# A graph layer with masked attention and four experts: whole-row sums stored inside the expert stream, the overflow note kept in SBUF, probability copies in halves

## What was changed

The sums are stored with all 24 columns of A, in one piece for each partition, by a DMA issued in the last body of the message phase ahead of that body's own store; before, 20 of the 24 columns were stored after all bodies. The overflow note stays in SBUF over the phases, and GpSimd reduces it to a flag inside the message phase; before, it was stored and loaded again at two phase borders, and reduced in the general phase. The count of edges pauses in every tenth body instead of every ninth, the scan and the sums begin one body earlier, and the clamped share is added after the takes of the bodies at 8, 9 and 10 behind the start of the sums, instead of ahead of takes at 9 and 11. The copies of the transposed probabilities are made one PSUM bank at a time, with a signal for each half in both directions. In the last phase the early chunks are added over two turns fewer, so the last two late bodies have none.

```diff
 # attention phase
             def take_transposed(u):
-                act.wait_ge(s_pt, u + 1)
                 if u >= PTR:
                     act.wait_ge(s_pv, (u - PTR) // 4 + 1)
-                act.activation(pT[:, u % PTR, :], ps[:, T0:T0 + 2, :].rearrange("p b n -> p (b n)"), ACT.Copy).then_inc(s_pc, 1)
+                for half in range(2):
+                    act.wait_ge(s_pt, 2 * u + half + 1)
+                    act.activation(pT[:, u % PTR, half * 512:half * 512 + 512], ps[:, T0 + half, :], ACT.Copy).then_inc(s_pc, 1)
...
             def transposed(u):
                 pe.wait_ge(s_exp, u + 1)
-                if u:
-                    pe.wait_ge(s_pc, u)
                 for c in range(TN):
+                    if u and c % 4 == 0:
+                        pe.wait_ge(s_pc, 2 * u - 1 + c // 4)
                     last = pe.transpose(ps[:, T0 + c // 4, (c % 4) * P:(c % 4 + 1) * P], sc[:, u % SCR, c * P:(c + 1) * P], ident[:, :])
-                last.then_inc(s_pt, 1)
+                    if c % 4 == 3:
+                        last.then_inc(s_pt, 1)
...
 # message phase
-        COUNT, SCAN, HOTS = 3, 75, 80
+        COUNT, SCAN, HOTS = 3, 74, 79
...
-            if at < 0 or at % 9 == 8 or at >= NSEG * NE * 9 // 8:
+            if at < 0 or at % 10 == 9 or at - at // 10 >= NSEG * NE:
                 return None
-            return at - at // 9
+            return at - at // 10
...
                 sp.wait_ge(x.s_take, 2 * n + 2)
+                if n == HOTS + 12:
+                    sp.wait_ge(s_done, 1)
+                    sp.dma_start(d.sums, A[:, :, :]).then_inc(s_out, 16)
                 sp.dma_start(d.early[n // NE, :, n % NE, :, :], x.y[:, n % 2, :, :]).then_inc(s_stored[n % 2], 16)
...
-            sp.wait_ge(s_over, 17)
-            sp.dma_start(d.over, over[:, :]).then_inc(s_out, 16)
-            sp.wait_ge(s_done, 1)
-            sp.dma_start(d.sums, A[:, :, 0:20]).then_inc(s_out, 16)
-            sp.wait_ge(s_out, 32)
+            sp.wait_ge(s_out, 16)
...
+            pool.wait_ge(s_over, 1)
+            pool.partition_all_reduce(d.flag[:, :], over[:, :], P, bass.bass_isa.ReduceOp.max).then_inc(s_over, 1)
+            pool.wait_ge(s_over, 2)
...
-                if at == 9:
-                    add_clamped_maximum()
                 take(n, 0)
...
-                if at == 11:
+                take(n, 1)
+                if at == 8:
+                    add_clamped_maximum()
+                if at == 9:
                     add_clamped_messages()
-                take(n, 1)
+                    add_clamped_rows((0, 1))
+                if at == 10:
+                    add_clamped_rows((2, 3))
+                    dve.sem_inc(s_done, 1)
...
 # general phase
-            sp.dma_start(over[:, :], d.over).then_inc(s_in, 16)
-            sp.wait_ge(s_flag, 1)
             overflow = sp.value_load(flag[0:1, 0:1], min_val=0, max_val=1)
...
-            pool.wait_ge(s_in, 16)
-            pool.partition_all_reduce(flag[:, :], over[:, :], P, bass.bass_isa.ReduceOp.max).then_inc(s_flag, 1)
-            pool.wait_ge(s_flag, 1)
...
 # last phase
-            turns = LATE - AHEAD
-            return range(EARLY * max(i - AHEAD, 0) // turns, EARLY * max(i + 1 - AHEAD, 0) // turns)
+            turns = LATE - AHEAD - 2
+            return range(EARLY * min(max(i - AHEAD, 0), turns) // turns, EARLY * min(max(i + 1 - AHEAD, 0), turns) // turns)
...
-    d.sums = scratch("sums_scratch", (P, P, 20))
+    d.sums = scratch("sums_scratch", (P, P, TROW))
```

More of the change, by code:

```diff
@@ L126, in attention_phase @@
         heads = sb("heads", [P, P], I32)
-        left, over = sb("left", [P, 2]), sb("a_over", [P, 1])
+        left, over = sb("left", [P, 2]), d.over
         pcol = sb("pcol", [P, 1])
@@ L279, in _ @@
             sp.dma_start(d.slots, spare[:, 0:SLOTS]).then_inc(s_kept, 16)
-            sp.dma_start(d.over, over[:, :]).then_inc(s_kept, 16)
-            sp.wait_ge(s_kept, 32)
+            sp.wait_ge(s_kept, 16)
         @block.gpsimd
@@ L470, in mask_and_maximum @@
                 if u >= SCR:
-                    dve.wait_ge(s_pt, u - SCR + 1)
+                    dve.wait_ge(s_pt, 2 * (u - SCR) + 2)
                 at = 2 * (u % 2)
@@ L743, in weighted_values @@
                 b = R // TN
-                pe.wait_ge(s_pc, 4 * q + 4)
+                pe.wait_ge(s_pc, 8 * q + 8)
                 if q % 16 == 0:
@@ L960, in message_phase @@
         HOT = P * HC
-        assert BLOCKS == 3 * NE and HOTS + 12 == BODIES
+        assert BLOCKS == 3 * NE and HOTS + 13 == BODIES
         G = sb("m_G", [P, SLOTS, TROW])
@@ L967, in message_phase @@
         adt, crow = sb("m_adt", [P, P, 4]), sb("m_crow", [P, TROW])
-        left, over = sb("m_left", [P, 2]), sb("m_over", [P, 1])
+        left, over = sb("m_left", [P, 2]), d.over
         dummy, dummy2 = sb("m_dummy", [P, 2]), sb("m_dummy2", [P, 4])
@@ L1031, in _ @@
             x.load_b2(sp, d)
-            sp.dma_start(over[:, :], d.over).then_inc(s_over, 16)
             x.load_expert(sp, d, 2)
@@ L1125, in beside @@
                         take_sums(4 * at + g)
-                if n == HOTS + 10 and f == 3:
+                if n == HOTS + 9 and f == 3:
                     act.wait_ge(s_last, 1)
@@ L1317, in take_counts @@
                 link(dve.tensor_scalar(left[:, 1:2], left[:, 0:1], 0.0, None, ALU.is_gt))
-                dve.wait_ge(s_over, 16)
                 dve.tensor_tensor(over[:, :], over[:, :], left[:, 1:2], ALU.max).then_inc(s_over, 1)
@@ L1383, in add_clamped_messages, with add_clamped_rows @@
                 link(dve.tensor_tensor(l, l, ad, ALU.add))
-                for hd in range(4):
+            def add_clamped_rows(heads):
+                ad = adt[:, :, :]
+                for hd in heads:
                     acc = A[:, :, 4 * hd:4 * hd + 4]
@@ L1388, in add_clamped_messages @@
                     link(dve.tensor_tensor(acc, acc, en, ALU.add))
-                dve.sem_inc(s_done, 1)
             for n in range(BODIES):
@@ L1439, in sem @@
             return ctx.enter_context(nc.semaphore(name))
-        over, flag = sb("g_over", [P, 1]), sb("g_flag", [P, 1], I32)
+        flag = d.flag
         ident, low = sb("g_ident", [P, P]), sb("g_low", [P, P])
@@ L1459, in general_phase @@
         ps = ctx.enter_context(nc.psum_tensor("g_ps", [P, 3, 512], F32))
-        s_in, s_setup, s_flag, s_v, s_pre, s_exp, s_init, s_stored = (
-            sem("g_s_" + n) for n in ("in", "setup", "flag", "v", "pre", "exp", "init", "stored"))
+        s_in, s_setup, s_v, s_pre, s_exp, s_init, s_stored = (
+            sem("g_s_" + n) for n in ("in", "setup", "v", "pre", "exp", "init", "stored"))
         s_e, s_next, s_idx, s_g, s_row, s_vv, s_sum, s_new, s_xx, s_yy, s_pool = (
@@ L1491, in _ @@
                 sp.wait_ge(s_back, 16)
-                sp.dma_start(d.sums, state[:, :, 0:20]).then_inc(s_out, 16)
+                sp.dma_start(d.sums, state[:, :, 0:TROW]).then_inc(s_out, 16)
                 sp.wait_ge(s_out, 16)
@@ L1530, in _ @@
         def _(act):
-            act.wait_ge(s_flag, 1)
             overflow = act.value_load(flag[0:1, 0:1], min_val=0, max_val=1)
@@ L1541, in _ @@
         def _(pe):
-            pe.wait_ge(s_flag, 1)
             overflow = pe.value_load(flag[0:1, 0:1], min_val=0, max_val=1)
@@ L1557, in _ @@
         def _(dve):
-            dve.wait_ge(s_flag, 1)
             overflow = dve.value_load(flag[0:1, 0:1], min_val=0, max_val=1)
@@ L1562, in _ @@
                 dve.wait_ge(s_setup, 5)
-                dve.wait_ge(s_in, 48)
+                dve.wait_ge(s_in, 32)
                 link(dve.memset(cnt[:, :], 0.0))
@@ L1653, in expert_phase @@
         gpar = sb("gpar", [P, 3, GC])
-        sums = sb("sums", [P, P, 20])
+        sums = sb("sums", [P, P, TROW])
         agg, sq = sb("agg", [P, P, GC]), sb("sq", [P, P, GC])
@@ L1863, in build @@
     d.slots = scratch("slots_scratch", (P, SLOTS))
-    d.over = scratch("over_scratch", (P, 1))
-    d.sums = scratch("sums_scratch", (P, P, 20))
+    d.sums = scratch("sums_scratch", (P, P, TROW))
     d.state = scratch("state_scratch", (M, ROW))
@@ L1868, in build @@
     d.scrap = scratch("scrap_scratch", (P, 32))
-    attention_phase(nc, d, 16)
     with ExitStack() as ctx:
+        d.over = ctx.enter_context(nc.sbuf_tensor("over", [P, 1], F32))
+        d.flag = ctx.enter_context(nc.sbuf_tensor("flag", [P, 1], I32))
+        attention_phase(nc, d, 16)
         x = Experts(nc, ctx)
```

## The computation

```
# attention over 16 graphs of 1024 nodes (8 heads of 32), masked by adj
h = layernorm(x); Q, K, V = h @ Wq.T + bq, h @ Wk.T + bk, h @ Wv.T + bv
attn = softmax(where(adj == 0, -inf, Q K^T / sqrt(32)))
x = x + (attn @ V) @ Wo.T + bo
# a graph attention over 1048576 edges scores four experts for each of the 16384 nodes
h = layernorm(x); g = h @ W_gat
src, dst = edges (clamped into range by the gather) plus one loop for each node
alpha = softmax over the edges of one dst of leaky_relu(a_src[src] + a_dst[dst])
agg = segment_sum(g[src] * alpha, dst) + b_gat
scores = mean over heads of layernorm(agg) * gamma + beta;  best two experts, softmax weights w
x = x + sum over e of w_e * (gelu(h @ W1[e] + b1[e]) @ W2[e] + b2[e])
```

## Baseline

| | |
|---|---|
| time, median of 3 (lowest to highest) | 5010.98 us (5010.02 to 5012.82) |
| the profiled execution, its own time | 5013.61 us |
| span of the profile | 5011.9 us |
| TensorE matmuls busy | 4698.1 us (94%) |
| VectorE busy | 3659.4 us (73%) |
| ScalarE busy | 2784.8 us (56%) |
| GpSimd busy | 1991.1 us (40%) |
| stored chunks loaded in the last phase, 2048 KB each | 8.7 us from issue to landing |

### Profiler output for the unedited kernel

The page is one execution under the profiler, slowest core; times in us unless marked ns, Lnnn a source line. Parts: engine busy times, 40 slices in busy tenths (PEclk is TensorE's granted clock), DMA queues, the critical chain, the costliest instruction groups (busy, mean ns, idle before and its releaser), DMA issues. The chain is left out here.

```text
span 5011.9 us, 105154 instructions
## 1 busy us (share of the span) xinstructions
PE 4698.1 (94%) x41612; PEld 3255.0 (65%) x41612; DVE 3659.4 (73%) x6947; ACT 2784.8 (56%) x4288; POOL 1991.1 (40%) x2479
## 2 busy tenths in 40 slices
PE   6999999999999999999999889999999999949998
PEld 3666666666666666666666656666666666626665
DVE  4988888896666666679998777778777757726555
ACT  3888888888888888888888711111111113112211
POOL 1111111116777777740110067777777752200000
PEclk9999999999999999999999999999999999979999
DMA  2122211111121121212111142222222321082454
GB/s 86 50 63 62 63 53 56 53 45 53 50 55 51 46 53 53 53 47 57 53 45 47 36 101 55 59 55 59 59 55 55 55 40 39 35 92 100 178 206 151
DMA packets 237000, 328.67 MB, mean 66 GB/s; under 512 B 101216, under 2 KB 165984, under 8 KB 233440
## 3 DMA queue, kind: packets, MB, share of 16 engines
q1 hardware_dynamic: 187360, 295.31, 19.8%
q0 software_dynamic: 49152, 26.63, 3.8%
HBM read 201.54 MB, written 103.47 MB: 61 GB/s over the span
## 5 line engine op out<-in xcount | busy, mean ns | idle before, releaser
L473 DVE CUSTOM_DVE_ANT_0 sc<-ps,mb 128x1024 f32<-128x1024 f32 x1024 | 1245.9, 1221 | 530.7 <-PE ps L729 305.3
L386 ACT ACTIVATE pT<-ps 128x1024 f32<-128x1024 f32 x1024 | 1048.4, 1024 | 403.0 <-PE ps L738 371.8
L738 PEld LDWEIGHTS ps<-ident,sc 128*128 128x128 f32 x8192 | 893.7, 141 | 500.4 <-issue 487.0
L925 ACT ACTIVATE x_hid<-x_ps,x_b 128x512 f32<-128x512 f32 x512 | 351.0, 687 | 1487.0 <-PE x_ps L916 1486.9
L379 ACT ACTIVATE sc<-sc,top 128x1024 f32<-128x1024 f32 x1024 | 1168.3, 1141 | 11.0 <-DVE top L473 10.3
L738 PE MATMUL ps<-ident,sc 128*128 128x128 f32 x8192 | 1099.9, 277 | 35.9 <-ACT pT L386 7.0
L1080 POOL DMA_INDIRECT m_G<-tab_scratch,m_arena x768 | 904.7, 1178 | 263.1 <-issue 226.8
L916 PE MATMUL x_ps<-x_xT,x_w 128*128 128x512 f32 x2048 | 925.1, 599 | 75.9 <-PEq L1434 67.8
L934 PE MATMUL x_ps<-x_w,x_hid 128*128 128x256 f32 x4096 | 937.2, 381 | 0.0
L934 PEld LDWEIGHTS x_ps<-x_w,x_hid 128*128 128x128 f32 x4096 | 766.4, 190 | 150.6 <-issue 59.6
L291 POOL TENSOR_SCALAR var<-mv 128x1 f32<-128x1 f32 x256 | 70.1, 274 | 1632.1 <-DVE mv L441 1631.4
(11 more groups left out here) (231 smaller groups left out, 4538.9 us busy)
## 6 DMA issues: line engine op xcount, KB each, us to landing
adjb<-in_adj SPq DMA_DIRECT2D x128, 512.0 KB
early_scratch<-x_y SPq DMA_DIRECT2D x92, 512.0 KB
l_early<-early_scratch SPq DMA_DIRECT2D x23, 2048.0 KB, 8.7
xb<-in_x SPq DMA_DIRECT2D x128, 128.0 KB, 3.7
qd<-qf SPq DMA_DIRECT2D x128, 128.0 KB
x_scratch<-xb SPq DMA_DIRECT2D x128, 128.0 KB
xnT_scratch<-xn2T SPq DMA_DIRECT2D x32, 512.0 KB, 4.6
x_xT<-xnT_scratch SPq DMA_DIRECT2D x32, 512.0 KB, 5.3
```

The costliest lines, as they stand in the source:

```text
L386: act.activation(pT[:, u % PTR, :], ps[:, T0:T0 + 2, :].rearrange("p b n -> p (b n)"), ACT.Copy).then_inc(s_pc, 1)
L473: dve.tensor_tensor_reduce(out=sc[:, u % SCR, :], in0=ps[:, at:at + 2, :].rearrange("p b n -> p (b n)"), in1=mb[:, T % 4, :], scale=1.0, s ...
L738: last = pe.transpose(ps[:, T0 + c // 4, (c % 4) * P:(c % 4 + 1) * P], sc[:, u % SCR, c * P:(c + 1) * P], ident[:, :])
L925: act.activation(self.hid[:, n % 2, f, :], self.ps[:, f % 2, :], ACT.Gelu, bias=self.b1[:, n % NE, f:f + 1]).then_inc(self.s_act, 1)
```

## On the chip

New time over old: 0.9755, so faster.

The changed kernel takes 4888.65 us (median of 4 runs, 4885.73 to 4890.24) against 5011.58 us before (4 runs of the same sessions): a ratio of 0.9755, 95% interval 0.9742 to 0.9767. That is 123 us less, where the prediction gave 76. The profiled execution took 4890.24 us, its span is 4888.5 us, 123.4 us less than the span before.

The account below looks back on a forecast made before the run. The prediction took TensorE to bound the kernel nearly throughout, 4698.1 of 5011.9 us busy. It summed 5011 - 53 (gap) - 3 (end) - 20 (attention) = 4935 us, range 4905 to 4962.

Parts of the forecast that it names:

- the copies in halves: In attention, halves let transposes and copies overlap; most of TensorE's wait was expected to go, 20 us net.
- TensorE waits there only 35.9 us for them, which caps that gain: In attention, TensorE's 35.9 us wait for the transposes and copies was taken as the upper limit of the halves' gain.
- ScalarE's idle time was read as slack: In attention, ScalarE's 403 us idle ahead of the copies; two copies cost at most 0.35 us over one of 1024 ns.
- the forecast's slower case: ScalarE sets attention's pace in half of 1024 units: 179 us more against 56 less, about 5134 us; chance of slower 0.03.
- the clamped share ahead of the last take: In TensorE's gap before the last stage, VectorE ran the clamped share before the last half's take: 8.2 us, to go.
- the stores: In the gap, stores of the overflow note and of 20 of 24 columns kept the block open: 47.6 us, to go.
- the note's reload: In the gap, the overflow note's reload and its reduction took until about 4485: 6.2 us, to go.
- 15 us of gap: Estimated gap left with whole-row store, take, barrier and branch, from TensorE's 67.77 us idle stretch: 53 us gained.
- one round of 16 adds ahead of the last take: At the kernel's end, 16 adds stood ahead of the last take; without them about 3 us gained.
- the earlier counting: Counting edges earlier was claimed to cost nothing, since TensorE sets its pace.

## Looking back

### Why the prediction was wrong

The time came out at 4888.65 us, below the range of 4905 to 4962, mainly because the forecast gave the copies in halves 20 us and they brought 52; those 32 us alone would have put it at 4903. The measured cause of the 123 us is fourfold: TensorE's gap between the last two phases (57 us), the copies in halves (52 us), the adds at the end (10 us), and the overflow note's store at the border behind attention (6 us by the traces).

**The step that failed: "TensorE waits there only 35.9 us for them, which caps that gain".** The step took TensorE, 96% busy in attention, for the engine that sets the pace, and its visible idle time before the transposes for all that could be won. (Of those 35.9 us the page's row of the transposes puts only 7.0 down to the copies.) With the copies in halves alone, and nothing else changed, the kernel took 4959.0 us against 5011.0, 52 us less. In that phase TensorE's busy time fell by 32 us between the two kernels, with the same matmuls: a busy time that shrinks with the same work held waits. The matmuls' own rows hardly changed (a transpose took 277 ns on the mean before and 279 after), so they overlap more than before. The ends of matmuls are modelled in the profile; the likeliest reading, which no run isolates, is that the modelled ends cover short waits. The row that did not hide it is the weight loads': 1882 us busy of 2785, 68%, in the same stretch. The Trainium skill says in Perfetto Trace Analysis, "Identifying the Most-Contended Engine", that the matmuls' busy share is a poor measure of how near TensorE is to its limit, and that the weight loads' share is one of the better ones. The trace here agrees: at 96% by matmuls and 68% by weight loads, the phase still became 52 us shorter.

**ScalarE's idle time was read as slack.** It was a term of the loop, and ScalarE, busy 85% of the stretch, was nearer to its limit by these rows than TensorE with its weight loads at 68%. Its wait ahead of the copies fell from 403.0 to 232.2 us. One unit near the end of the phase shows how in both timelines (columns: start us, us, engine, instruction, idle before). Before, one copy of 1024 columns waits for all eight transposes, and the next eight wait for the whole copy:

```profile
2859.56 1.09 PE L738 MATMUL ps<-ident,sc 128*128 128x128 f32 x8
...
2860.68 1.02 ACT L386 ACTIVATE pT<-ps 128x1024 f32<-128x1024 f32 x1 [0.59 <-PE ps L738]
2861.61 1.14 ACT L379 ACTIVATE sc<-sc,top 128x1024 f32<-128x1024 f32 x1
2861.85 1.06 PE L738 MATMUL ps<-ident,sc 128*128 128x128 f32 x8 [0.99 <-ACT pT L386]
```

After:

```profile
2807.59 1.09 PE L738 MATMUL ps<-ident,sc 128*128 128x128 f32 x8
2808.34 1.09 ACT L386 ACTIVATE pT<-ps 128x512 f32<-128x512 f32 x2 [0.34 <-PE ps L738]
...
2809.09 1.06 PE L738 MATMUL ps<-ident,sc 128*128 128x128 f32 x8 [0.19 <-ACT pT L386]
2809.32 1.15 ACT L378 ACTIVATE sc<-sc,top 128x1024 f32<-128x1024 f32 x1
```

The copy starts 0.75 us after the transposes' start instead of 1.12, while they still run into the other bank; the next exponential, which stands behind it in ScalarE's queue, starts at 1.73 instead of 2.05 us, and the next transposes at 1.50 instead of 2.29. Which direction carries it was measured. Two copies with both waits left whole took 5033.3 us, 22 more than before: that is the price of the additional instructions, far from the 179 us of the forecast's slower case, in which ScalarE set the pace in half of the 1024 units. Against those 5033.3 us, letting only the copy start early gave 72 us, letting only the transposes start early 41, and both 74. So ScalarE's wait for the second half of the transposes was the costly one, and TensorE's own wait, on which the forecast was built, the smaller; once the copy starts early, loosening TensorE's wait adds only 2 us.

**The gap: right in mechanism, 4 us short.** The forecast counted 8.2 us for the clamped share ahead of the last take, 47.6 for the stores and 6.2 for the note's reload, and left 15 us of gap. All three pieces went, and 10.6 us are left, since the whole-row store of 1536 KB landed in 5.1 us beside the last store of the stream; SyncE's last wait there is for that store of the stream, 5.5 us, and no longer for the sums. The gap's largest piece was tested alone: with the sums in whole rows but stored where they had been, the store landed in 11.4 instead of 46.9 us, the gap shrank to 32.5 us and the kernel took 4976.3 us against 5006.2. So the 16384 pieces of 80 bytes were the store's cost; the other 22 us of the gap went with the clamped share (about 8), the note's stores and reload, and the store's new place, which were not run apart. The Trainium skill says in DMA: Bandwidth & Descriptors, "Specifications", that pieces under 512 bytes do not reach the line rate. The trace agrees: here they reached 28 GB/s (1.31 MB in 46.9 us), and pieces of 12288 bytes 308 GB/s (1.57 MB in 5.1 us), or 138 GB/s in the store's old place (11.4 us).

**The end: 3 us forecast, 10 found.** The forecast saw one round of 16 adds ahead of the last take. There were two: the last late body also had an early chunk, whose adds and store came behind everything else. The chain of waits before shows that second round only as 6.9 us of "issue" between two stores; the timeline before has it as work of VectorE:

```profile
4980.53 13.98 PE L934 MATMUL x_ps<-x_w,x_hid 128*128 128x256 f32 x64
...
5000.16 6.80 DVE L1825 SCALAR_TENSOR_TENSOR l_res<-l_early,l_gate,l_res 128x256 f32<-128x256 f32 x16
...
5008.05 0.75 POOL L1727 DMA_DIRECT2D out<-l_res  x1 [6.93 <-issue]
```

After, the last take follows TensorE's last matmul (4881.11) at once:

```profile
4867.13 13.98 PE L935 MATMUL x_ps<-x_w,x_hid 128*128 128x256 f32 x64
...
4881.15 0.69 DVE L944 TENSOR_TENSOR l_y<-x_ps,x_b 128x512 f32<-128x512 f32 x1 [2.69 <-PE x_ps L935]
...
4884.56 0.75 POOL L1723 DMA_DIRECT2D out<-l_res  x1 [13.76 <-DVEq L1818]
```

With the early chunks' adds spread over two turns fewer, and nothing else changed, the kernel took 4997.5 us against 5006.2 and ended 7.4 us after TensorE, as the changed kernel does.

**Left out: the note's first store.** At the border behind attention the kernel before also waited for the store of the note, and the forecast had no term for it. The stretch from the note's computation to the first expert matmul fell from 25.6 to 18.9 us.

The timeline before, from the two stores to the first instruction of the message phase:

```profile
2879.97 0.32 SPq L279 DMA_DIRECT2D slots_scratch<-spare  x1
2880.34 0.42 SPq L280 DMA_DIRECT2D over_scratch<-a_over  x1
2890.09 0.20 POOL L1067 MEMSET m_ident<- 128x128 f32 x1 [16.32 <-POOLq L858]
```

After:

```profile
2827.98 0.32 SPq L279 DMA_DIRECT2D slots_scratch<-spare  x1
2831.71 0.20 POOL L1066 MEMSET m_ident<- 128x128 f32 x1 [10.60 <-POOLq L859]
```

From the slots' store to the next phase it is 3.7 us instead of 10.1, so the 512 bytes of the note cost 6.4 us. SyncE's last wait for a store there is 7.9 us for the note's before and 2.0 us for the slots' after; with the copies in halves alone, where the note is still stored, the same stretch takes 10.0 us. The note's store was not taken out alone.

**Right:** the earlier counting and the moved clamped share cost nothing to speak of; the expert bodies of the message phase took 1516.6 us against 1515.6. The last phase's bodies took 1.5 us more; why was not looked into.

Summed up by the two traces, the forecast of 4935 us missed 32 us in attention, 7 at the end, 7 at the first border and 4 in the gap, and had not counted 2.5 us that came back.

### What to carry to other kernels

Where two engines hand one buffer back and forth, idle time on the second engine ahead of each hand-over can be part of the loop and not slack, and a first engine that is 96% busy by its matmuls may still be waiting. Compare the other engine's busy share with the weight loads' share (here 85% against 68%), and look for the gain of an earlier hand-over in the waiting engine's row. Signal by PSUM bank so that the reader starts on the first while the second is written: here that was worth 72 us in 1024 hand-overs, for 22 us of additional instructions, and once the reader starts early the other direction adds little (2 us). Store what the next phase waits for in whole rows, and look for a phase's last adds and smallest stores behind rows that the chain calls "issue".

### What was not expected of the hardware

A store to DRAM of 0.5 KB in 128 pieces of 4 bytes took 8.3 us from issue to landing, at both phase borders of the kernel before; beside it 384 KB in rows of 3 KB landed in 2.3 us, and the load of the same 0.5 KB, at the second border, took 1.9 us. In these stores the landing time did not go by the bytes: the small pieces were the slow ones.

Two copies of 512 columns, 598 ns each by the rows, ran as a pair in 1.09 us where one of 1024 took 1.02: the rows of the two overlap by about 0.1 us, so the sum of their durations (1.20 us) overstates the price of a split.
